# Second attention of a two-layer gated stack: probabilities turned in ten pieces of 128 keys, another order within a step, value weights turned at the stage's head

## The reference, cut to the stage that is changed

The stack is an attention over 77 context keys, a mixture of 8 experts with one choice per row, a second attention over the same keys, and a second mixture with two choices. Only the second attention is changed.

## Time and profile before

| what | value |
|---|---|
| time, median of 3 runs | 430.13 us (429.3 to 430.39) |
| the profiled execution's own time | 429.56 us |
| its span in the profile | 427.6 us |
| TensorE / VectorE / ScalarE / GpSimd busy, whole span | 330.3 / 266.1 / 198.7 / 207.6 us |
| TensorE / VectorE / ScalarE busy from 240 to 250 us (second attention) | 9.12 / 7.32 / 7.45 us |
| granted TensorE clock, 190 to 200 us and 200 to 280 us | 0.64 and 1.00 |
| turn of one value block piece at the routing (L398), from 98.94 us | 12 turns, 2.82 us |
| GpSimd's build of `vt_blk` (L388), 128 x 308 each | 4 in 3.24 us from 85.15 us, median 0.70 us |
| GpSimd idle after its builds, before L1037 at 101.03 us | 9.99 us |
| copy of one full probability bank (L775) | 0.58 us mean |

### The profile page before, as it was taken

How to read it: one execution, slowest core, us unless ns; L and a number is a source line. 1 busy time by engine, 2 the same in 40 slices (tenths; PEclk the granted TensorE clock), 3 DMA queues, 4 the chain that set the end, 5 groups by cost and what they waited for, 6 DMA issues and landing times.

```text
span 427.6 us, 9252 instructions
## 1 busy us (share of the span) xinstructions
PE 330.3 (77%) x3034; PEld 278.3 (65%) x3035; DVE 266.1 (62%) x695; ACT 198.7 (46%) x538; POOL 207.6 (49%) x218
## 2 busy tenths in 40 slices
PE   1879999965799999538999999941599888888600
PEld 1546888753799999516667676630499877778500
DVE  2488999967355555257877777558566555554434
ACT  3565777636133323227777777726043322233122
POOL 1244787751667774421122222102477777777712
PEclk9996999976699999957999999975589999999955
DMA  6793000010111110096000000000011111111162
GB/s 185 295 375 97 14 19 21 19 33 0 43 38 51 43 49 32 32 319 173 2 15 14 15 15 14 15 26 1 18 51 51 49 55 49 53 51 49 51 193 110
DMA packets 19350, 29.27 MB, mean 68 GB/s; under 512 B 4349, under 2 KB 11313, under 8 KB 19185
## 3 DMA queue, kind: packets, MB, share of 16 engines
q1 hardware_dynamic: 14625, 19.60, 14.2%
q0 software_dynamic: 3968, 8.13, 6.0%
q10 hardware_dynamic: 720, 1.05, 0.7%
HBM read 21.56 MB, written 7.21 MB: 67 GB/s over the span
## 4 chain that ended last, share of the span: by engine, by line
PE 55%; POOL 13%; DVE 9%; ACT 8%; issue 8%; DMA 5%; SPq 0%; DVEq 0%; ACTq 0%
PE ps L1142 13%; PE ps L1152 7%; POOL y_scratch L1092 6%; POOL xg L1085 6%; PE ps L633 5%; PE ps L654 4%; PE ps L847 3%; PE ps L817 3%; PE ps L852 2%; PE ps L602 2%; PE ps L837 2%; PE ps L1065 2%; ACT probs_t L775 2%; DMA y_scratch<-y_out,ids_put 1%; PE ps L333 1%
## 5 line engine op out<-in xcount | busy, mean ns | idle before, releaser
L1142 PE MATMUL ps<-xg_t,score_mat 128*128 128x128 f32 x680 | 92.5, 287 | 0.2
L1142 PEld LDWEIGHTS ps<-xg_t,score_mat 128*128 128x128 f32 x680 | 85.4, 201 | 1.6 <-issue 0.8
L1092 POOL DMA_INDIRECT y_scratch<-y_out,ids_put x62 | 63.8, 1029 | 29.7 <-DVE y_out L1221 16.6
L1085 POOL DMA_INDIRECT xg<-xn_scratch,ids_get x62 | 61.2, 987 | 30.2 <-issue 16.7
L1152 PE MATMUL ps<-w_down,work 128*128 x496 | 65.2, 275 | 0.1
L1152 PEld LDWEIGHTS ps<-w_down,work 128*128 128x128 f32 x496 | 60.2, 192 | 0.3 <-issue 0.3
L1167 ACT COPY xg_t<-ps 128x128 f32<-128x128 f32 x62 | 16.4, 265 | 79.2 <-PE ps L1132 79.2
L1198 DVE COPY score_mat<-shared 128x512 f32 (+1 forms) x62 | 33.3, 540 | 18.2 <-issue 12.0
L1213 DVE TENSOR_TENSOR work<-ps,b_up 128x512 f32<-128x512 f32 x39 | 26.9, 690 | 24.3 <-PE ps L1142 24.0
L802 POOL TENSOR_SCALAR xn<-base,mv,rs 128x128 f32<-128x128 f32 x16 | 12.9, 806 | 59.6 <-ACT rs L792 59.6
L1132 PE MATMUL ps<-k_sb,xg 128*128 128x128 f32 x62 | 19.6, 316 | 18.5 <-DMA xg<-xn_scratch,ids_get 16.9
(11 more groups left out here) (194 smaller groups left out, 646.5 us busy)
## 6 DMA issues: line engine op xcount, KB each, us to landing
shared<-in_w SPq DMA_DIRECT2D x1, 4096.0 KB, 18.1
xn_scratch<-xo SPq DMA_DIRECT2D x32, 64.0 KB, 1.7
shared<-in_w SPq DMA_DIRECT2D x1, 2048.0 KB, 10.1
base<-y_scratch SPq DMA_DIRECT2D x6, 256.0 KB, 4.5
res<-in_x SPq DMA_DIRECT2D x1, 1024.0 KB, 7.7
xg<-xn_scratch,ids_get POOLq DMA_INDIRECT x62, 2.5
y_scratch<-y_out,ids_put POOLq DMA_INDIRECT x62, 2.3
wkv_sb<-in_wkv SPq DMA_DIRECT2D x1, 512.0 KB, 4.3
```

Source lines behind the costliest of these rows:

```text
L1085: pool.indirect_dma_start(xg[:, t % RING, :], None, xn_dram, bass.IndirectOffsetOnAxis(ap=ids_get[:, t:t + 1].bitcast(U32), axis=0)).then_ ...
L1092: pool.indirect_dma_start(y_dram, bass.IndirectOffsetOnAxis(ap=ids_put[:, j:j + 1].bitcast(U32), axis=0), y_out[:, j % RING, :], None).the ...
L1142: last = nc.tensor.matmul(bank[:, c % 4 * P:(c % 4 + 1) * P], w_slot[:, q, c * P:(c + 1) * P], xg_t[:, q, :], start=True, stop=True)
```

```diff
-GCHUNKS = [(a, min(P, GK - a)) for a in range(0, GK, P)]
+CHUNKS = -(-H1 * NKEY // P)
+SHARES = [[c for c in range(CHUNKS) if c * P < (g + 1) * GK and (c + 1) * P > g * GK] for g in range(GROUPS)]
+PAIRS = [(SHARES[g][k], g) for k in range(max(len(of) for of in SHARES)) for g in range(GROUPS) if k < len(SHARES[g])]
...
-        value_mat = sb("value_mat", [P, B * 5, D])
-
-        temp = sb("temp", [P, 8 * CTX + B * H0 * NKEY])
+        value_mat = sb("value_mat", [P, B * CHUNKS, D])
+
+        temp = sb("temp", [P, B * CHUNKS * P])
+        value_rows = temp[:, :].rearrange("p (b n) -> p b n", b=B)
         kv_t = temp[:, 0:8 * CTX].rearrange("p (c n) -> p c n", c=8)
         vw_t = temp[:, 8 * CTX:8 * CTX + B * H0 * NKEY].rearrange("p (b c) -> p b c", b=B)
         key_blk = sb("key_blk", [P, B, GK])
-        vt_blk = sb("vt_blk", [P, B, GK])
-        value_blk = sb("value_blk", [P, B, len(GCHUNKS), D])
...
         def pool_build_blocks(pool):
 
+            pool.wait_ge(prep.turned, B * 2)
+            nc.gpsimd.memset(value_rows[:, :, H1 * NKEY:], 0.0).then_inc(blk.built, 1)
             pool.wait_ge(init.mask, KEPT)
             wait_copied(pool, 9)
-            for rows, dst in ((1, vt_blk), (0, key_blk)):
+            for rows, heads, dst, name in ((1, H1, value_rows, "head_rows"), (0, GH, key_blk, "head_local")):
                 for b in range(B):
-                    nc.gpsimd.tensor_tensor(dst[:, b, :].rearrange("p (h k) -> p h k", k=NKEY),
-                                            spread(kv1_t[:, rows, b * NKEY:(b + 1) * NKEY], [P, GH, NKEY], 1),
-                                            spread(kc("head_local"), [P, GH, NKEY], 2), ALU.mult).then_inc(blk.built, 1)
-
-        BLOCK_BANKS = (0, 2, 3, 6)
+                    nc.gpsimd.tensor_tensor(dst[:, b, 0:heads * NKEY].rearrange("p (h k) -> p h k", k=NKEY),
+                                            spread(kv1_t[:, rows, b * NKEY:(b + 1) * NKEY], [P, heads, NKEY], 1),
+                                            spread(kc(name), [P, heads, NKEY], 2), ALU.mult).then_inc(blk.built, 1)
+
+        VALUE_BANKS = (0, 1, 2, 3, 4, 5, 7)
+        N_VALUE_FILLS = B * CHUNKS // 4
 
         def pe_turn_blocks(pe):
-            for b, bank in enumerate(BLOCK_BANKS):
-                pe.wait_ge(blk.built, b + 1)
-                for c, (a, size) in enumerate(GCHUNKS):
-                    last = nc.tensor.transpose(ps[0:size, bank, c * P:(c + 1) * P], vt_blk[:, b, a:a + size], ident)
+            pe.wait_ge(blk.built, 1 + 2 * B)
+            for n in range(N_VALUE_FILLS):
+                if n >= len(VALUE_BANKS):
+                    pe.wait_ge(blk.copied, n - len(VALUE_BANKS) + 1)
+                for k in range(4):
+                    last = nc.tensor.transpose(ps[:, VALUE_BANKS[n % len(VALUE_BANKS)], k * P:(k + 1) * P],
+                                               temp[:, (4 * n + k) * P:(4 * n + k + 1) * P], ident)
                 last.then_inc(blk.turned, 1)
 
         def act_copy_blocks(act):
-            act.wait_ge(init.zero, 2)
-            for b, bank in enumerate(BLOCK_BANKS):
-                act.wait_ge(blk.turned, b + 1)
-                nc.scalar.activation(value_blk[:, b, 0:2, :], ps[:, bank, 0:2 * P].rearrange("p (c d) -> p c d", d=D),
-                                     ACT.Copy, scale=gate_t[:, 1:2])
-                rows = GCHUNKS[2][1]
-                nc.scalar.activation(value_blk[0:rows, b, 2, :], ps[0:rows, bank, 2 * P:3 * P], ACT.Copy,
-                                     scale=gate_t[0:rows, 1:2]).then_inc(blk.copied, 1)
+            for n in range(N_VALUE_FILLS):
+                act.wait_ge(blk.turned, n + 1)
+                nc.scalar.activation(value_mat[:, 4 * n:4 * n + 4, :],
+                                     ps[:, VALUE_BANKS[n % len(VALUE_BANKS)], :].rearrange("p (c d) -> p c d", d=D),
+                                     ACT.Copy, scale=gate_t[:, 1:2]).then_inc(blk.copied, 1)
...
-        NC = len(GCHUNKS)
+        FILLS = [range(c, min(c + 4, CHUNKS)) for c in range(0, CHUNKS, 4)]
+        NC = len(FILLS)
         seen, seen_twice = NT, 2 * NT
-        q_ps, out_ps, o_ps, sums_ps = ps[:, 6, 2 * P:3 * P], ps[:, 6, 3 * P:4 * P], ps[:, 7, 0:P], ps[:, 7, P:2 * P]
+        q_ps, out_ps, o_ps, sums_ps = ps[:, 6, 2 * P:3 * P], ps[:, 5, P:2 * P], ps[:, 7, 0:P], ps[:, 7, P:2 * P]
...
-                if i_out is not None:
-                    dve.wait_ge(s.pv, seen + i_out + 1)
-                    nc.vector.tensor_tensor(res[:, i_out, :], out_ps, base[:, i_out, :], ALU.add).then_inc(s.res, 1)
                 if i_rows is not None:
                     dve.wait_ge(s.base, i_rows + 1)
                     nc.vector.bn_stats(stats[:, i_rows % 2, :], base[:, i_rows, :]).then_inc(s.st_a, 1)
                 if i_out is not None:
-                    dve.wait_ge(s.res, seen + i_out + 1)
-                    nc.vector.bn_stats(stats[:, 2 + i_out % 2, :], res[:, i_out, :]).then_inc(s.st_b, 1)
+                    dve.wait_ge(s.pv, seen + i_out + 1)
+                    nc.vector.tensor_tensor(res[:, i_out, :], out_ps, base[:, i_out, :], ALU.add).then_inc(s.res, 1)
                 if i_rows is not None:
                     dve.wait_ge(s.st_a, seen + i_rows + 1)
                     if i_rows >= 4:
                         dve.wait_ge(s.xn, seen + i_rows - 3)
                     nc.vector.bn_aggr(mv[:, i_rows % 4, :], stats[:, i_rows % 2, :]).then_inc(s.mv_a, 1)
                 if i_out is not None:
+                    dve.wait_ge(s.res, seen + i_out + 1)
+                    nc.vector.bn_stats(stats[:, 2 + i_out % 2, :], res[:, i_out, :]).then_inc(s.st_b, 1)
...
-                i_values, = tiles(t, VALUES_2)
-                if i_values is not None:
-                    dve.wait_ge(s.rec, seen + i_values + 1)
-                    nc.vector.tensor_tensor(o_t[:, :], o_ps, sums_r[:, 1, :], ALU.mult).then_inc(s.o_t, 1)
-                if i is not None:
                     dve.wait_ge(s.max, seen + i + 1)
                     if i >= 1:
                         dve.wait_ge(s.exp, seen + i)
                     nc.vector.tensor_tensor(by_head(sub), scores_ps,
                                             spread(mx[:, :].rearrange("p (g h) -> p g h", g=GROUPS),
                                                    [P, GROUPS, GH, NKEY], 3), ALU.subtract).then_inc(s.sub, 1)
+                i_values, = tiles(t, VALUES_2)
+                if i_values is not None:
+                    dve.wait_ge(s.rec, seen + i_values + 1)
+                    nc.vector.tensor_tensor(o_t[:, :], o_ps, sums_r[:, 1, :], ALU.mult).then_inc(s.o_t, 1)
...
+            act_copy_blocks(act)
             for t in STEPS_2:
                 i, = tiles(t, SOFTMAX_2)
                 if i is not None:
@@ -759,6 +763,18 @@
                     if i_router >= 2:
                         act.wait_ge(s.logit, seen + i_router - 1)
                     nc.scalar.copy(xo_t[:, i_router % 2, :], xo_ps).then_inc(s.xo_t, 1)
+                i_a, i_b = tiles(t, RSTD_A_2, RSTD_B_2)
+                slot = (t - 1) % 4
+                if i_a is not None or i_b is not None:
+                    if i_a is not None:
+                        act.wait_ge(s.mv_a, seen + i_a + 1)
+                    if i_b is not None:
+                        act.wait_ge(s.mv_b, seen + i_b + 1)
+
+                    both = slice(slot if i_a is not None else 4 + slot, 5 + slot if i_b is not None else 1 + slot, 4)
+                    nc.scalar.activation(rs[:, both, 0:1], mv[:, both, 1:2], ACT.Ln, bias=kc("eps")).then_inc(s.ln_a, 1)
+                    act.wait_ge(s.ln_a, seen + t)
+                    nc.scalar.activation(rs[:, both, 1:2], rs[:, both, 0:1], ACT.Exp, scale=-0.5).then_inc(s.rs_a, 1)
...
-                        size, at = GCHUNKS[c][1], (i % 2 * NC + c) * GROUPS
+                        at, n = i % 2 * CHUNKS + FILLS[c][0], len(FILLS[c])
                         act.wait_ge(s.turned, seen_twice + i * NC + c + 1)
-                        nc.scalar.copy(probs_t[0:size, at:at + GROUPS, :],
-                                       ps[0:size, turn_banks[c], :].rearrange("p (g n) -> p g n", g=GROUPS)
+                        nc.scalar.copy(probs_t[:, at:at + n, :],
+                                       ps[:, turn_banks[c], 0:n * P].rearrange("p (c n) -> p c n", n=P)
                                        ).then_inc(s.probs_t, 1)
...
-            pe.wait_ge(blk.built, 2 * B)
+            pe_turn_blocks(pe)
             rows_of = [slice(32 * g, 32 * g + 32) for g in range(GROUPS)]
 
             def turn_probs(i, c):
-                a, size = GCHUNKS[c]
-                for g in range(GROUPS):
-                    last = nc.tensor.transpose(ps[0:size, turn_banks[c], g * P:(g + 1) * P],
-                                               expd[i % 2][:, g * GK + a:g * GK + a + size], ident)
+                for n, chunk in enumerate(FILLS[c]):
```

(109 more changed lines are left out.)

1 line of the change is left out of this document (removed).

## The result

The kernel with the change takes 437.91 us (median of 4 runs, 437.28 to 438.68) against 429.72 us for the kernel before in the same measurement: a ratio of 1.0209, 95% interval 1.0177 to 1.0240. It is slower by about 2.1%, where 426.4 us was forecast and 430.0 us was the end of the range.

The account below looks back on a forecast made before the run. TensorE's loop at 4.8 to 5.2 us, then VectorE's at 5.2 us, bound the step; step gains sum to 3.5 us, clock gains 0.5, constants cost 0.3; forecast 426.4 us, range 422.5 to 430.0.

Parts of the forecast that it names:

- the new order: Second attention's step: ScalarE's copies of xn and xo move ahead of the values, freeing most of TensorE's 0.42 us idle.
- GpSimd's longer build: GpSimd's building for the values: four times as much, about 7.5 us more, taken to fit inside 9.99 us of idle.
- The thirteenth products: Second attention's value and sum products, 12 to 13 pairs each: the unpartnered last pair adds 0.13 to 0.5 us a step.
- TensorE's step: TensorE's own loop in the second attention: from 5.46 us a step to 4.8 to 5.2 us.
- Two turns fewer: Second attention on TensorE: dropping 2 of 12 turns per step saves about 0.25 us.
- A second loop over VectorE: Second attention: scores, output product, addition, maximum and subtraction through VectorE bind a step at 5.2 us.
- The turns and copies of the value weights: Before the second attention: 40 turns and ten copies, the copies about 6 us, fit TensorE's 9.6 us of idle.
- keep the clock up: Second attention's first scores: the turns beforehand may hold TensorE's clock, worth 0 to 2.5 us, counted as 0.5.
- The wider constants: The kernel's constants become wider, at a cost of 0.3 us.
- The one way to a slower time: Whole kernel: lone products at 0.5 us a step, VectorE latency and delayed routing together give 432 us; slower, chance 0.10.
- a hold-up of the routing: GpSimd's build lasting longer delays the routing by 1 us, one condition for the slower time of 432 us.
- some latency in VectorE's loop: Second attention: 0.2 us of missed latency on VectorE, one condition for the slower time of 432 us.

## Why the prediction was wrong

Forecast were 426.4 us and a gain; measured were 437.91 us and a loss of 8.2 us. The main causes are two. The thirteenth value and sum product of each tile cost 0.43 us a step on TensorE: without them the kernel took 431.49 us, 6.4 us less. And GpSimd's four long build instructions held up VectorE and what waits for it at the end of the first attention by 4.3 us: with the build cut to a quarter the kernel took 434.39 us, 3.5 us less. A wait of 1.3 us at the stage's head is the third. Against them stand 3.1 us that the new order saves in the second attention. With all three costs out the kernel took 425.63 us, and with the new order alone put into the kernel before 425.37 us.

- **GpSimd's longer build was put "inside 9.99 us of idle" and priced at nothing. This is the step that failed most clearly; it cost 4.3 us.** Its own size was nearly right: 7.5 us more were forecast, and the four instructions took 9.48 us, 6.2 more than before. GpSimd was free; what was not asked is which engine its instructions stand in the way of. VectorE's multiply of 616 columns began 0.11 us after GpSimd's first long instruction (2.27 us) and took 2.82 us instead of 1.07, and the norm's writes behind it 1.78 and 1.47 us instead of 0.89 and 0.65. Those two writes ended within 0.1 us of the end of a GpSimd instruction. The stretch from that multiply to the routing took 15.71 us instead of 11.42. The same build in sixteen short instructions, more of GpSimd's time in all, brought it to 12.79 us. A warning stood in the trace of before: beside the short builds, VectorE's write of the norm took 0.89 and 0.65 us, and 0.35 us once they were over. The Trainium skill, page "SBUF — State Buffer", section "SBUF: two separate sides", says that VectorE and GpSimd share a pair of ports as an exclusive lock that the one that starts first keeps for its whole instruction, and that VectorE needs it in a two-port mode, or with two SBUF inputs against a GpSimd instruction that reads SBUF; by that rule the trace agrees, with 2.82 us for the multiply from SBUF and 0.28 us for the addition that reads PSUM.
- **The thirteenth products were estimated at 0.13 to 0.5 us a step; they took 0.43, and TensorE's step, put at 4.8 to 5.2 us, came to 5.64.** The estimate held, but the sum around it did not. By its own terms (5.46, less 0.25 for two turns, less up to 0.42 for the order, plus 0.13 to 0.5) it gives 4.9 to 5.3 us. And the two savings of 0.67 us gave 0.24: 5.46 before, 0.24 less by the new order, nothing by the turns, 0.43 more by the products. The two ends of the estimate match two mechanisms, a cost per instruction and a row of column groups with three of four idle, and nothing in the forecast chose between them. With sixteen products in place of thirteen the kernel took 437.40 us and a step 5.65 us, against 437.91 and 5.64 us, so it is the row. The Trainium skill, page "TensorEngine Tiling (Array Packing)", section "Key Properties", says that different tiles of the array can load and multiply in parallel; by that rule the trace agrees, since 48 product instructions took 1.45 us, and 52 and 64 both took 1.88 us.
- **The new order was to free most of the 0.42 us in which TensorE waited for a probability copy.** The mechanism was right, the worth was not: with the new order alone put into the kernel before, that wait is gone, and a step takes 5.22 us instead of 5.46, 0.24 less; the kernel takes 425.37 us, 0.9907 of the time before. That this is near the forecast of 426.4 us is luck. The forecast had the two saved turns in it, which gave nothing, and put the 5.2 us of a step on VectorE.
- **Two turns fewer were to save 0.25 us a step.** They save 0.18 us of TensorE's work and nothing of the step: the logits now wait 0.25 us for ScalarE's second copy, which the longer last fill had covered. Ten pieces without the thirteenth product take 5.21 us a step, twelve pieces 5.22.
- **A second loop over VectorE was to bind at 5.2 us.** It did not. From the scores to the end of VectorE's subtraction the kernel after takes 4.92 us (240.37 to 245.29), where 5.1 us were forecast, and the next scores start 0.72 us later. With the new order alone the slack is about 0.3 us, and TensorE, without a wait in its products, sets the step.
- **The turns and copies of the value weights were to fit the idle time before the stage, and perhaps to keep the clock up, counted at 0.5 us.** They fit: 4.59 and 5.89 us. But the load of the first mixture's results came 3.67 us after the last scatter instead of 2.39, and with 4 turns instead of 40 it was 2.40 us again. Most of this is one data packet of the scatter that starts as a 16 KB packet of an instruction queue ends, 2.35 us after the scatter's issue; the scatter's last packet comes 0.9 us later by it. The clock gave nothing: TensorE was idle for 5.77 us after the turns, and the granted clock stood at 0.50 from 191 us, as at the stage's head before.
- **The wider constants were to cost 0.3 us.** The runs cannot tell: profiled executions reach the end of the first attention between 85.0 and 88.0 us.

The one way to a slower time that was named put 432 us on lone products at 0.5 us, a hold-up of the routing of 1 us and some latency in VectorE's loop. Its first part was nearly the truth; its second was a quarter of it; the third was not there, and the late scatter was not in it.

## What to carry to other kernels

An idle engine is not a free place to put work. Before work goes to an idle GpSimd, look at what VectorE does from SBUF at that time, and at the longest single GpSimd instruction: four of about 2.4 us cost 4.3 us here, the same work as sixteen of 0.7 us cost 1.4.

When small products run side by side in column groups, count the longest group. Cutting keys into ten equal pieces saved two turns of twelve and made one group four products long where all had three; the three others could have had a fourth for nothing.

When a change bundles an order with a layout, time them apart: here one part took 3 to 4 us off and hid in a bundle that lost 8.

## What the runs showed that was not expected

VectorE's multiply of 616 columns from SBUF took 0.80, 1.07, 1.27 and 2.82 us, for the same instruction, by what GpSimd was doing beside it. GpSimd was held up in turn: its instruction that began while the multiply was under way took 2.81 us where its neighbours took 2.25 and 2.27.

Thirteen and sixteen products of one kind in four column groups take the same time to 0.01 us.

Thirty-six more turns on TensorE, in time that nobody else wanted, made the load behind a scatter come 1.3 us later; ten ScalarE copies at the same time did not. One of the scatter's sixteen data packets started late, when a 16 KB packet of an instruction queue ended, in all five kernels with the turns and in none of the three without them. Why that packet falls there with the turns, and the last 0.4 us of the delay, stay open.
